# The memory gate and the weight products of a decoder kernel's second layer as threads of one block

## The diff under test

The block of its own is gone. Its work becomes threads at the head of layer 1's block: "memory" (29 slots with the last of "start"), the first four slots of "start" of batch 0, and "fold" (31 slots), braided. SyncE fetches the features of batches 0 to 5 during layer 0's finish of batch 6; the weights come on ScalarE's queue in three pieces. Squares go from VectorE to ScalarE, and the sum of the six squares of a norm from a VectorE reduction to identity matmuls. Of the symmetric 6 x 6 matrix only the upper triangle is scanned; products with the mirrored entries (`ROW_B`) replace the rest. Two smaller changes stand in `feed_pe`: a wait `bf.moved`, and the two branches' factors swapped.

```diff
 def finish_sp(sp, q, i, out_of):
 ...
+            if i == FEATURES_EARLY:
+                sp.wait_ge(S("zn_ready"), 2 * B)
+                sp.wait_ge(S("feat_out"), 80 * FEATURES_EARLY)
+                for k in range(FEATURES_EARLY):
+                    features(sp, k, S("feat_early"))
...
+        FEATURES_EARLY = 6
...
-                for i in range(6):
-                    st.post(dve.tensor_tensor(n2, L[0][:, i, :], wt, ALU.mult))
-                    st.settle()
-                    st.post(dve.tensor_tensor(outer, L[0], bc(n2, 6), ALU.mult))
-                    st.settle()
-                    for j in range(6):
-                        st.post(dve.tensor_tensor_scan(MM[:, j, 1:T + 1], dt_, outer[:, j, :], 0.0, ALU.mult, ALU.add))
-                    st.settle()
-                    if i >= 2:
-                        dve.wait_ge(S("row_summed"), i - 1)
-                    st.post(dve.tensor_tensor(rows_[i % 2], MM[:, :, 0:T], bc(rdp[:, i, :], 6), ALU.mult), S("row_ready"))
...
+        MEMORY_LOOP = [[(0, 6, (0, 3)), (0, 6, (3, 6)), "rows"], [(1, 5, (1, 3)), (1, 5, (3, 6)), "rows"], [(2, 4, (2, 6)), "rows"],
+                       [(3, 3, (3, 6)), "rows"], [(4, 2, (4, 6)), "rows"], [(5, 1, (5, 6)), "rows"]]
+        MEMORY = 8 + sum(len(part) for part in MEMORY_LOOP) + 6
...
+            for i, parts in enumerate(MEMORY_LOOP):
+                for part in parts:
+                    if part == "rows":
+                        if i:
+                            dve.wait_ge(S("row_summed"), i)
+                        st.post(dve.tensor_tensor(ROW_A[:, i:6, :], MM[:, i:6, 0:T], bc(RDP[:, i, :], 6 - i), ALU.mult), S("row_ready"))
+                        if i < 5:
+                            st.post(dve.tensor_tensor(ROW_B[:, i:5, :], MM[:, i + 1:6, 0:T], RDP[:, i + 1:6, :], ALU.mult), S("row_ready"))
+                        st.settle()
+                    else:
+                        first, n, (lo, hi) = part
+                        if lo == first:
+                            st.post(dve.tensor_tensor(factor, LINES[0][:, i, :], weights_t, ALU.mult))
+                            st.settle()
+                            st.post(dve.tensor_tensor(OUTER[:, i:6, :], LINES[0][:, i:6, :], bc(factor, n), ALU.mult))
+                            st.settle()
+                        for j in range(lo, hi):
+                            st.post(dve.tensor_tensor_scan(MM[:, j, 1:T + 1], decays, OUTER[:, j, :], 0.0, ALU.mult, ALU.add))
+                        st.settle()
+                    yield
...
+        def memory_pe(pe):
...
+            yield from idle(5)
+            pe.wait_ge(S("squared"), 2)
+            for s in range(2):
+                for c_ in range(6):
+                    ins = pe.matmul(NORMS[:, s * T:(s + 1) * T], ident, SQ[1 - s][:, c_, :], start=c_ == 0, stop=c_ == 5)
+            ins.then_inc(S("norms_ready"), 1)
...
+        def fold_pe(pe, pair):
+            for u, (needs, (pe_part, _)) in enumerate(folds):
+                if u == 0:
+                    pe.wait_ge(S("lay1_a"), 16)
+                    pe.wait_ge(S("lay1_b"), 16)
+                if u == FOLDS_FIRST:                    # 4
+                    pe.wait_ge(S("lay1_c"), 16)
...
+                yield
...
             pe.wait_ge(S("z_ready"), TT * (i + 1))
             bf.fill(turn(pe, bf.claim(pe), Zb[i % 2]), "dve")
             yield
+            bf.moved(pe)
...
-            chains(opened(0))
-            tally(0, (("hot", 0, HOT_FIRST + HOT_REST),))
+            chains((("memory", 0, MEMORY), ("start", 0, 1)), (("start", 0, OPEN - 1),), (("fold", 0, FOLDS),))
+            tally(0, (("hot", 0, HOT),))
...
             def _(sp):
                 sp.dma_start(X1s[0][:], x4_d[1]).then_inc(S("x_in0"), 16)
+                for i in range(FEATURES_EARLY, B):
+                    features(sp, i, S("feat_in"))
+                sp.dma_start(Z[:, 0, :], gate_d[1:B + 1].rearrange("b h t -> (b h) t")).then_inc(S("feat_in"), 16)
                 sp.dma_start(idx_i, itok[0]).then_inc(S("idx_in"), 16)
...
+                act.dma_start(arena[:, 0:LAY1_A], lay1[:, 0:LAY1_A]).then_inc(S("lay1_a"), 16)
+                act.dma_start(arena[:, LAY1_B:LAY1_N], lay1[:, LAY1_B:LAY1_N]).then_inc(S("lay1_b"), 16)
+                act.dma_start(arena[:, LAY1_A:LAY1_B], lay1[:, LAY1_A:LAY1_B]).then_inc(S("lay1_c"), 16)
```

More of the change, by code:

```diff
@@ L1981, in finish_sp, with features @@
             yield
+        FEATURES_EARLY = 6
+        def features(sp, i, loaded):
+            sp.dma_start(big[i * H:(i + 1) * H, 0:4096].rearrange("h (m n) -> h m n", m=4),
+                         feat[i + 1].rearrange("m (h c) t -> h m (c t)", h=H)).then_inc(loaded, 16)
         def layer0_programs(block, mode, x_of, out_of, b_of):
@@ L2085, in _ @@
                 sp.wait_ge(S("feat_out"), 80 * batches)
+                if batches == B:
+                    sp.wait_ge(S("feat_early"), 16 * FEATURES_EARLY)
                 sp.wait_ge(S("x_out"), 16 * batches)
@@ L2535, in decoder, with _ @@
-        clear_block()
+            with nc.Block() as block:
+                @block.sync
+                def _(sp):
+                    for i in range(FEATURES_EARLY):
+                        features(sp, i, S("feat_early"))
+                    sp.wait_ge(S("feat_early"), 16 * FEATURES_EARLY)
+            clear_block()
+        close_stage()
         work = arena[:, LAY1_N:LAY1_N + 9700]
@@ L2559, in decoder, with six @@
         qkb_masked = gate_s[:, 0:4]
+        def six(ap):
+            return ap.rearrange("p (c t) -> p c t", c=6)
+        pl = big[:, 0:4096].rearrange("p (m c t) -> p m c t", m=4, c=4)
+        RDP, OUTER = six(big[:, 0:1536]), six(big[:, 1536:3072])
+        roots = [big[:, 3072 + i * 512:3584 + i * 512].rearrange("p (s t) -> p s t", s=2) for i in range(2)]
+        LINES = [six(work[:, 3588 + i * 1536:5124 + i * 1536]) for i in range(2)]
+        MM = work[:, 6660:8202].rearrange("p (c t) -> p c t", c=6)
@@ new lines, in decoder, with flat512 @@
+        SQ = [six(haloU[:].rearrange("p h s c -> p (h s c)")), six(work[:, 6660:8196])]
+        ROW_A, ROW_B = SQ[0], work[:, 8202:9482].rearrange("p (c t) -> p c t", c=5)
+        decays, weights_t = dtmp[:, 0:T], ZT[:, 1, :]
+        SUMS, NORMS = [SM[0], SM[1], SC], PT[0]
+        LAY1_A, LAY1_B = LAY1_AT["yq"][0], LAY1_AT["qkv_b"][0]
+        turned = {"memv": Zb[1], "finv": Y, "fQ": OUT, "fK": X2}
+        def flat512(ap):
+            return ap[:].rearrange("p k n -> p (k n)")[:, 0:512]
@@ new lines, in decoder, with wide, square, turn_square @@
+        T1, T2 = [flat512(AM[0]), flat512(AM[1])], [flat512(Yb[0]), flat512(OT)]
+        halves = [T1, T2]
+        T1r = Zb[0]
+        bT = small[:, 32:64]
+        mT = ZT[:, 0, :].rearrange("p (c n) -> p c n", c=2)
+        def wide(name):
+            return [k3(w1(name), 2)[:, k, :] for k in range(2)]
+        def square(name):
+            return k3(w1(name), 2)
+        def turn_square(name):
+            def pe_part(pe, bank):
+                for k in range(2):
+                    for t in range(2):
+                        ins = pe.transpose(bank[:, k * 256 + t * P:k * 256 + (t + 1) * P],
+                                           k3(w1(name), 2)[:, t, k * P:(k + 1) * P], ident)
+                return ins
+            def act_part(act, bank):
+                return act.activation(turned[name][:], two(bank), ACT.Copy)
+            return pe_part, act_part
@@ new lines, in turn_back, with pe_part, act_part, turn_biases @@
+        def turn_back(br, half):
+            def pe_part(pe, bank):
+                for m in range(4):
+                    ins = pe.transpose(bank[:, m * P:(m + 1) * P], k3(w1(f"fU{br}"), 4)[:, m, half * P:(half + 1) * P], ident)
+                return ins
+            def act_part(act, bank):
+                return act.activation(halves[br][half], bank[:], ACT.Copy)
+            return pe_part, act_part
+        def turn_biases():
+            def pe_part(pe, bank):
+                for br in range(2):
+                    for k in range(2):
+                        n = 2 * br + k
+                        pe.transpose(bank[:, n * KE:(n + 1) * KE], k3(w1("b8"), 2)[0:KE, br, k * P:(k + 1) * P],
+                                     ident[0:KE, 0:KE])
+                for k in range(2):
+                    ins = pe.transpose(bank[:, 256 + k * P:256 + (k + 1) * P], w1("memv_b")[:, k * P:(k + 1) * P], ident)
+                return ins
+            def act_part(act, bank):
+                act.activation(bT, bank[:, 0:32], ACT.Copy)
+                return act.activation(mT, bank[:, 256:512].rearrange("p (c n) -> p c n", c=2), ACT.Copy)
+            return pe_part, act_part
@@ new lines, in product_half, with pe_part, act_part, product_square @@
+        def product_half(left, right, to, m):
+            def pe_part(pe, bank):
+                for k in range(2):
```

(168 more changed lines are left out.)

372 lines of the change are left out of this document (114 added, 258 removed).

## What the kernel has to compute

```python
def exterior(p1, p2):
    parts = [p1[..., i] * p2[..., j] - p1[..., j] * p2[..., i] for i, j in _PAIRS4]
    L = jnp.stack(parts, axis=-1)                       # 6 components
    n = jnp.maximum(jnp.linalg.norm(L, axis=-1, keepdims=True), 1e-12)
    return L / n
...
write_lines = exterior(w1, w2)
read_lines = exterior(r1, r2)
Jw = jnp.einsum('bthi,ij->bhtj', write_lines, _J6)
rd = jnp.transpose(read_lines, (0, 2, 1, 3))
outer = Jw[..., :, None] * Jw[..., None, :]             # 6 x 6, symmetric
outer_scaled = outer * decay_inv[None, :, :, None, None]
M_cumsum = jnp.cumsum(outer_scaled, axis=2)
...                                                     # shifted by one token
M_all = M_cumsum * decay_fwd[None, :, :, None, None]
rd_M = jnp.einsum('bhti,bhtij->bhtj', rd, M_all)
score_M = jnp.sum(rd_M * rd, axis=-1)
score_M2 = jnp.sum(rd_M * rd_M, axis=-1)
alpha = jax.nn.sigmoid(iter_mix)
mem_score = (1 - alpha) * score_M + alpha * score_M2
mem_val = x @ memv_w.T + memv_b
gate = jax.nn.sigmoid(x @ memg_w.T + memg_b)
gated = jax.nn.sigmoid(mem_score_t * mem_scale) * gate
gated = jnp.mean(gated, axis=-1, keepdims=True)
return (seq_out + gated * mem_val) @ out_w.T + out_b
```

## Baseline

| what | us |
|---|---|
| median of three runs | 2574.84 (2568.9 to 2577.97) |
| the profiled execution: its own time | 2571.01 |
| the profiled execution: span | 2569.2 |
| end of layer 0: last store issued (`gate_d<-GS`) | at 1293.01 |
| load of layer 1's weights, issue to landing | 21.4, issued at 1318.47 |
| load of `Z<-gate_d`, issue to landing | 12.3, issued at 1306.11 |
| TensorE busy in the whole span | 2203.8 (86%) |
| VectorE busy in the whole span | 1340.0 (52%) |

### Profiler output for the unedited kernel

One profiled execution on the slowest core, in us unless ns is written; L12 is line 12 of the kernel. 1 busy time (PEld: TensorE's weight loads), 2 busy tenths in 40 slices (PEclk: granted clock), 3 DMA queues, 4 the chain that ended last, 5 costly groups with the idle time before them and its releaser, 6 DMA issues. The chain is left out here.

```text
span 2569.2 us, 38948 instructions
## 1 busy us (share of the span) xinstructions
PE 2203.8 (86%) x13569; PEld 1547.9 (60%) x13637; DVE 1340.0 (52%) x3927; ACT 995.6 (39%) x3145; POOL 362.7 (14%) x639
## 2 busy tenths in 40 slices
PE   8588888889999987897727789899999999999887
PEld 4266665656777764676514456566666666766654
DVE  7245556464635454321149457565656565666441
ACT  3133535445454534352212245444434344444320
POOL 2044252332504142001000000000000000000000
PEclk9767989888899978997859699999999999999988
DMA  8000000001233111445550000000000000000000
GB/s 305 9 5 1 5 5 10 9 9 32 97 103 106 44 38 51 154 175 194 166 168 0 15 10 5 6 5 10 5 5 10 5 10 5 6 5 5 5 1 9
DMA packets 50763, 116.27 MB, mean 45 GB/s; under 512 B 8192, under 2 KB 30464, under 8 KB 46976
## 3 DMA queue, kind: packets, MB, share of 16 engines
q1 hardware_dynamic: 49024, 109.49, 12.6%
q0 software_dynamic: 1536, 4.20, 0.5%
HBM read 90.20 MB, written 23.46 MB: 44 GB/s over the span
## 5 line engine op out<-in xcount | busy, mean ns | idle before, releaser
L690 ACT ACTIVATE PRS<-PT 128x384 f32<-128x384 f32 (+1 forms) x512 | 266.1, 520 | 653.7 <-PE PT L621 653.5
L755 DVE TENSOR_REDUCE negmax<-SM 128x2 f32<-128x512 f32 x432 | 283.5, 685 | 194.3 <-PE SM L584 96.7
L621 PE MATMUL PT<-const_sb,PRS 128*128 128x128 f32 x1664 | 309.6, 304 | 51.7 <-ACT PRS L690 49.5
L705 ACT ACTIVATE PRS<-SM,negmax 128x128 f32<-128x128 f32 x608 | 248.1, 420 | 184.8 <-DVE negmax L755 184.8
L621 PEld LDWEIGHTS PT<-const_sb,PRS 128*128 128x128 f32 x1664 | 206.1, 153 | 147.6 <-issue 97.6
L2758 DVE TENSOR_SCALAR arena<-arena 128x256 bf16<-128x256 bf16 x1024 | 210.3, 279 | 9.9 <-PE SC L2776 9.0
L574 PE MATMUL SM<-haloU,QM 32*128 32x128 f32 (+1 forms) x1056 | 172.9, 376 | 7.1 <-ACT PRS L705 4.7
L574 PEld LDWEIGHTS SM<-haloU,QM 32*128 32x128 f32 x1056 | 131.2, 216 | 22.8 <-ACT PRS L705 8.6
L2776 PE MATMUL SC<-arena,identb 128*128 128x256 bf16 x1024 | 138.2, 278 | 2.4 <-DVE arena L2758 2.4
L636 PE MATMUL OA<-PRS,big 128*32 128x256 f32 (+1 forms) x1024 | 133.7, 387 | 3.0 <-ACT PRS L690 3.0
L574 PE MATMUL SC<-haloU,QM 32*128 32x128 f32 (+1 forms) x480 | 111.3, 388 | 28.3 <-ACT PRS L705 28.3
(11 more groups left out here) (565 smaller groups left out, 4072.3 us busy)
## 6 DMA issues: line engine op xcount, KB each, us to landing
arena<-lay SPq DMA_DIRECT2D x50, 1024.0 KB, 4.9
arena<-lay SPq DMA_DIRECT2D x1, 7700.5 KB, 21.4
rows<-OT SPq DMA_DIRECT2D x2, 3456.0 KB, 32.4
arena<-lay SPq DMA_DIRECT2D x1, 3862.0 KB, 20.6
arena<-rows SPq DMA_DIRECT2D x25, 128.0 KB, 2.6
arena<-lay SPq DMA_DIRECT2D x25, 128.0 KB, 5.1
rows<-arena SPq DMA_DIRECT2D x25, 128.0 KB, 4.4
rows<-OT SPq DMA_DIRECT2D x1, 2432.0 KB, 21.3
```

The costliest lines, as they stand in the source:

```text
L621: ins = pe.transpose(bank[:, o:o + P], PR[n % 4][:, t, k * P:(k + 1) * P], ident)
L690: act.activation(dst, src, ACT.Copy).then_inc(S("probs_moved"), 1)
L705: ins = act.activation(dst, src, ACT.Exp, bias=negmax[:, h, r:r + 1], accum_out=rsum[:, t, h:h + 1])
L755: st.post(dve.tensor_reduce(negmax[:, ORDER[s], :], two(banks[s % NB]), AX.X, ALU.max, negate=True), S("max_ready"))
```

## On the chip

Change in run time: -0.59%.

The changed kernel took 2561.63 us, the kernel before 2576.51 us (medians of 15 runs each): a ratio of 0.9941, 95% interval 0.9917 to 0.9965. That is 15 us faster, where 54 were forecast. The profiled execution took 2557.03 us, with a span of 2555.1 us. VectorE's busy time fell from 1340.0 to 1316.4 us, TensorE's stayed (2203.8 and 2207.4 us).

The account below looks back on a forecast made before the run. Features' loading, VectorE's gate and batch 0's opening stand in a row and set the end, as nothing of layer 1 overlaps them. 8 + 18 + 26 + 4 - 2 = 54 us saved, so 2521 us, range 2506 to 2540.

Parts of the forecast that it names:

- the loads: Head of layer 1: 8 to 9 us until VectorE starts, where features had loaded for 17 us; 8 us saved.
- the gate: VectorE's gate computation in layer 1, before 100 us: done some 83 us after the features, 18 us saved.
- batch 0's opening: Between gate and layer 1's first scores: all but the memory values runs inside the gate's time; 26 of 30 us saved.
- a warm start of the first attention: Layer 1's first attention no longer starts at half clock; some 4 us saved.
- the early fetch: Fetching features early, together with the added wait in the feed thread, costs about 2 us.
- VectorE's part: In the gate: with its work cut, VectorE alone would need some 72 to 75 us instead of 100.
- The term for TensorE: In the gate: TensorE, already nearly full in the loop and given norms and opening, adds some 10 us to VectorE's time.
- The way to slower: 31 slots each gain two microseconds of crossed waits, feed wait breaks all eight batches' attention: about 2590 us; chance of slower 0.02.

## Afterwards

### Why the prediction was right in direction and wrong in size

The forecast was 54 us: 8 from the loads, 18 from the gate, 26 from batch 0's opening, 4 from a warm start of the first attention, less 2 for the early fetch. The profiles show 7.4, minus 3.0, 18.0, 2.9 and minus 10.2, in sum 15.1 us; the medians differ by 15 us. That the two agree is in part luck. (The profiled spans differ by 14.1 us: the changed kernel's stood 4.5 us ahead before the first change acted, and was 6.2 us slower after the first attention.) 39 us are missing, 21 of them in the gate.

**Main cause: TensorE's program paces the memory gate, so the VectorE work that was taken out became waits; 21 of the 39 missing us are there.** Before, VectorE computed the gate in 100.1 us with some 6 us of waits, and TensorE was as full in the loop (19.06 of 20 us). The change cut VectorE's work there, but left the sums and the products of weights on TensorE and added the norm sums and the opening. The gate took 103.1 us, of which VectorE waited 33. With the symmetric matrix alone, put into the kernel before, VectorE did 15 scans less and waited 15.4 us for row sums instead of 2.9, beside a TensorE busy for 60.6 of 63 us; the gate took 100.6 us. With all but four of the weight products moved behind the gate it took 85.3 us (one execution).

**The prediction's step on the gate failed.** It said that VectorE alone would need 72 to 75 us and that TensorE would add some 10. VectorE's part held: the savings that it lists come to 24.4 us (which leaves 75.7 us, not 72 to 75), its busy time fell by 23.6 us, and the gate's 103.1 us less 32.7 us of waits are 70.4. The term for TensorE failed: the waits were 33 us and not some 10. It had the row that shows TensorE full, and it named both the added work and the fifth product's wait for the last weights ahead of the norms; these weights landed 29.4 us after the first load, forecast 24.5. But it still took VectorE's chain as the base of the sum, and did not lay the two in-order programs side by side. Doing so shows two idle times that don't overlap: VectorE stands 10.2 us for the norms, then TensorE works for only 6.55 of 16.9 us because the first row sum is next in its order, and then its 38.9 full microseconds hold VectorE back. With the norms put ahead alone, the waits for row sums grew from 14.4 to 21.1 us and the gate still took 101.8 us. With twelve weight products put into TensorE's idle time as well, the same work took 88.1 us, and the kernel 2552.95 us (ratio 0.9917, 0.9883 to 0.9952). So the order cost 9 to 15 us of the missing 21: 15.0 against the changed kernel (2.9 of them a shorter wait for the second weight piece), 13.7 against the one with the norms ahead, and 9.4 against the kernel without early feature loads, which has the change's order and whose gate took 97.5 us, all weights being there. When the weights land is thus worth up to 5.6 us. The lower granted clock is in these figures: over the same work, up to the first scores, TensorE was busy for 84.9 us at 0.82 in the change and for 81.6 us at 0.89 with the twelve products moved. The Trainium skill, "PSUM — Partial Sum Buffer", section "Engine vs sequencer instructions", says that matmuls start and complete in program order; the trace agrees, as TensorE stood 10.0 us at the first row sum with 20 products left.

**The loads: close, and by luck.** VectorE started 9.5 us after the first load, forecast as 8 to 9, instead of 17.0. But in two other kernels with the same code for these loads it started 16.8 and 17.8 us after, so the saving hangs on a fraction of a microsecond in the order of issue (the last part has the table).

**The opening: right mechanism, too large.** 18.0 of 26 us came. From the gate's copy to the first scores it took 12.2 us, not 4: TensorE was busy for all of it, and besides the memory values it still did the last four weight products. This opening is where most of the gain comes from; the kernel with the symmetric matrix alone, which left the opening as it was, took 27.0 us for it, so some 3 us of the 18.0 may be no effect of the change.

**The first attention: near, but not shown to be the change's.** From the first scores to the next transpose it took 46.05 us instead of 48.98. Before, the granted clock was 0.67 in the first 26 us, after, 0.87. But with the symmetric matrix alone and the opening as before it took 46.81 us at 0.78, and the kernels with the new opening took 45.15 to 47.02 us.

**The early fetch: right sign, five times too small.** It was put at 2 us with the feed thread's added wait. The six loads share the DMA engines with the gather of batch 6, and the time from the last expert store to the addition grew from 9.5 to 19.7 us. With the loads taken out of layer 0 it was 9.5 us again; in four other kernels that kept them it was 19.8 to 21.2 us. All the same they pay with this order of loads: without them VectorE started 42.3 us after the first load, the gate took 97.5 us, and the kernel 2577.54 us (ratio to the kernel before 1.0005, 0.9986 to 1.0025).

**The way to slower** (slots that pass all engines add crossed waits) did act, at about 33 us of VectorE's waits in the gate instead of 62, and so was a loss within a gain. What the added wait in the feed thread (the feed-forward work) costs was not measured by itself; from the first attention on, the kernels with it took 1074.6 to 1084.2 us and the two without it 1071.4 and 1076.5 us, so a cost of a few microseconds stays open.

### What to carry to other kernels

When two engines are both nearly full in a loop, don't count on what shortening one engine's work takes out: here it shortened nothing until the other's work was moved. So sum the busy time of each over the whole stretch, and look for idle times that don't coincide. Work merged into one in-order program should stand where that engine waits for its partner, not evenly over the slots; here this order took 9 to 15 us off a stretch of 103. Look at which small load is issued last beside large ones on another queue: where it came 0.1 us or more behind the second weight piece, VectorE began 16.8 us or more after the first load, otherwise 9.5 and 11.3 us. Issuing all the small loads ahead was not tried; with the gates' load alone put first, VectorE began 22.4 us after the first load, as the features had moved behind. Keep bulk prefetches away from a gather on the path: here they cost 10.2 us.

### What the hardware showed that I had not expected

How long a small load takes went with whether it was issued before or after a large one on another queue (one profiled execution of each kernel). The last feature or gate load, the second weight piece and the third (5.4 MB) were issued within microseconds of each other:

| kernel | last small load against the second piece | VectorE starts after the first load |
|---|---|---|
| the change | 0.8 us ahead | 9.5 us |
| twelve weight products ahead of the loop | 0.5 us ahead | 11.3 us |
| norms ahead of the last weights' product | 0.2 us behind | 16.8 us |
| all but four weight products behind the gate | 0.5 us behind | 17.8 us |
| twelve products ahead, gates' load first | behind (features, issued from 0.1 us behind on) | 22.4 us |
| all feature loads at the head | 3.5 us behind | 42.3 us |

The DMA summary of the changed kernel by queue (packets, MB, share of the engines' time), around the head:

```profile
q10 hardware_dynamic: 432, 7.89, 36.8%
q1 hardware_dynamic: 1152, 1.72, 15.9%
```

ScalarE's queue (q10) moved 18.3 KB a packet (7.89 MB / 432), SyncE's (q1) 1.5 KB (1.72 MB / 1152). The Trainium skill, "DMA: Bandwidth & Descriptors", section "Queues, rings and completion order", says that each DMA engine takes turns between its queues packet by packet. With such packets SyncE's queue would get only a small part of the bytes once the weights are queued; that fits the table, but no run here varied the packets, so it is argued and not shown. In the first four rows the code of these loads is the same, and yet the order of issue differed, so some of the spread between executions (2539 to 2570 us for the changed kernel) may stem from there; that too was not tested.
